# A windowed top-k attention and FFN layer: normalisation and requantisation on other engines, new instruction orders, and a program without loops

**Profile.** One profiled execution on the slowest core, in us unless ns is written; L12 is line 12 of the kernel. 1 busy time (PEld: TensorE's weight loads), 2 busy tenths in 40 slices (PEclk: granted clock), 3 DMA queues, 4 the chain that ended last, 5 costly groups with the idle time before them and its releaser, 6 DMA issues. The chain is left out here.

```text
span 6750.8 us, 219104 instructions
## 1 busy us (share of the span) xinstructions
PE 5629.6 (83%) x60782; PEld 4411.8 (65%) x60782; DVE 5903.9 (87%) x14767; ACT 5058.9 (75%) x13108; POOL 5460.3 (81%) x5729
## 2 busy tenths in 40 slices
PE   4888888888888888888888888888888888888897
PEld 2666666666666666666666666666666666666665
DVE  3889888898888898888898888898888898888987
ACT  2777777777777777777777777777777777777787
POOL 8888888888888888888888888888888888888875
PEclk9999999999999999999999999999999999999999
DMA  2323223322322332323232223233223233222322
GB/s 56 93 88 91 90 87 90 90 90 90 90 87 90 89 90 89 90 88 91 88 91 90 89 88 92 87 91 90 88 89 90 88 91 91 87 90 89 92 81 67
DMA packets 520179, 593.72 MB, mean 88 GB/s; under 512 B 69072, under 2 KB 445104, under 8 KB 518864
## 3 DMA queue, kind: packets, MB, share of 16 engines
q1 hardware_dynamic: 518864, 577.85, 28.4%
HBM read 340.48 MB, written 116.79 MB: 68 GB/s over the span
## 5 line engine op out<-in xcount | busy, mean ns | idle before, releaser
L459 ACT ACTIVATE hq<-hb 128x512 fp8e5<-128x512 f16 x1728 | 1070.8, 622 | 676.8 <-DVE hb L644 676.8
L797 PE MATMUL bank<-sel,nx_u 128*102 128x384 f16 x4608 | 935.0, 350 | 720.9 <-DVE sel L630 468.0
L405 POOL TENSOR_TENSOR z<-y,b2q 128x384 f16<-128x384 f16 x576 | 524.0, 910 | 1022.5 <-ACT y L459 1022.3
L630 DVE TENSOR_TENSOR sel<-iota,pos_t 128x768 f16<-128x768 f16 x1152 | 1284.1, 1153 | 1.2
L797 PEld LDWEIGHTS bank<-sel,nx_u 128*102 128x102 f16 x4608 | 571.5, 134 | 978.9 <-issue 819.3
L413 POOL TENSOR_TENSOR rstd<-var,mhalf 128x8 f32<-128x8 f32 x603 | 996.1, 1652 | 12.9 <-DVE var L688 12.1
L759 PE MATMUL bank<-xg,bilin 102*102 102x128 f32 x6912 | 992.4, 280 | 0.7 <-ACT xg L459 0.7
L644 DVE TENSOR_SCALAR hb<-h,b1q 128x512 f16<-128x512 f16 x1728 | 975.9, 566 | 8.0 <-ACT h L459 8.0
L459 ACT ACTIVATE h<-bank 128x512 f16<-128x512 f32 x1728 | 972.4, 600 | 3.8 <-PE bank L786 0.7
L759 PEld LDWEIGHTS bank<-xg,bilin 102*102 102x102 f32 x6912 | 809.1, 169 | 65.8 <-issue 1.0
L459 ACT ACTIVATE gs<-bank 102x384 f32<-102x384 f32 x1152 | 571.1, 496 | 245.4 <-PE bank L759 245.4
(11 more groups left out here) (91 smaller groups left out, 13907.6 us busy)
## 6 DMA issues: line engine op xcount, KB each, us to landing
pos_b<-pos_scratch SPq DMA_DIRECT2D x1152, 192.0 KB, 3.4
nx_u<-nx SPq DMA_DIRECT2D x576, 204.0 KB, 2.2
xr<-in_x SPq DMA_DIRECT2D x1152, 96.0 KB, 2.4
out<-xr SPq DMA_DIRECT2D x1152, 96.0 KB, 2.2
pos_scratch<-posr SPq DMA_DIRECT2D x72, 48.0 KB, 1.7
w1f<-in_w_t SPq DMA_DIRECT2D x1, 144.0 KB
w2f<-in_w_t SPq DMA_DIRECT2D x1, 144.0 KB
iota<-in_iota SPq DMA_DIRECT2D x1, 96.0 KB
```

The lines of the kernel that those rows point to most:

```text
L459: nc.scalar.activation(dst, src, ACT.Copy, saturate=False if dst.dtype == f8 else None).then_inc(done, 1)
L630: last = V.tensor_tensor(sel[:, w], iota[:].unsqueeze(1).broadcast_to([128, 2, KEEP, HEADS]), ranks.unsqueeze(2).broadcast_to([128, 2, KEE ...
L797: last = T.matmul(bank[k][0:CX, 0:HEADS * KEEP], nx_u[:, n % 2, 2 * k + n // 2, :], sel[:, k, n // 2].rearrange("p j h -> p (j h)"), start ...
```

**Timings so far.**

- time, median of 3 runs: 6750.87 us (6690.13 to 6750.91)
- profiled execution: 6752.97 us, span 6750.8 us
- VectorE (DVE) busy: 5903.9 us, 87%
- TensorE (PE) busy: 5629.6 us, 83%
- GpSimd (POOL) busy: 5460.3 us, 81%
- ScalarE (ACT) busy: 5058.9 us, 75%
- granted TensorE clock, mean: 0.965

**Computes.**

```python
def layer(x):
    # windows of 16 x 16 tokens, 6 heads, the best 64 tokens of each head (token 0 always)
    xw     = windows(_ln_c(x))                          # (1152, 256, 96)
    logits = sigmoid(xw @ Wr)                           # (1152, 256, 6)
    vals, idx = top_k(logits, 64)                       # per window and head
    Q, K, V = split(xw[idx] @ Wqkv)                     # per head
    attn   = softmax(Q @ K.T / 4) @ V * vals
    scat   = zeros.at[idx].add(attn @ Wo)               # back to the tokens
    x = x + unwindow(scat) @ projW.T + projb
    t = _ln_t(x)                                        # second layer norm
    h = relu(q_acc(q_acc(q_mul(t) @ q_mul(W1).T) + q_mul(b1)))
    y = q_acc(q_acc(q_mul(h) @ q_mul(W2).T) + q_mul(b2))
    return x + y
```

**Change tried.**

- The first layer norm's scaling goes from GpSimd (subtract, multiply, multiply to half precision) to ScalarE (four `Identity` activations with scale and bias, and a copy); GpSimd computes the bias -mean x rstd and keeps the low part and the second norm.
- Rounding the hidden layer to 8-bit values goes from three ScalarE copies to one VectorE instruction over 128 x 1536; it works on the bits, viewed as integers, and leaves the values in half precision, so the second FFN product has f16 operands.
- The bias `b2` is added by VectorE instead of GpSimd.
- The order in every queue is new, and some steps move by one slot: the attention product `att` and its scatter to the unit after, the second norm and the FFN one later.
- `nx_u` and `sel` have two buffers; the residual goes to a ring `x2` of its own; SyncE issues rank loads and staging before stores and loads.
- Top-k steps are spread over the slots, with `vals` in two buffers.
- All loops are written out, and all addresses are constants.

```diff
-            with eng.Fori(4, GROUPS - 1) as g:
-                slot(g * GU, "LNPQRABDCE", s=g - 1)
...
+            for z in range(-1, UNITS + LEAD + LAST + 1):
+                slot(z, z % BODY, z // GU)
...
 # GpSimd
-                    nc.gpsimd.tensor_tensor(z16[:], y16[:], b2q[:].unsqueeze(1).broadcast_to([128, 4, C]), ALU.add)\
-                        .then_inc(z_done, 1)
...
-                    nc.gpsimd.tensor_tensor(xn[:], xc[:], scale, ALU.mult).then_inc(xn_done, 1)
-                    nc.gpsimd.tensor_tensor(hi, xc[:], scale, ALU.mult).then_inc(nh_done, 1)
...
+                    nc.gpsimd.tensor_tensor(shift1[:], nmean1[:], rstd[:, 0].unsqueeze(2), ALU.mult).then_inc(shift1_done, 1)
...
 # ScalarE
-                    evac(hq[:, k], hb[:, k], hq_ready)
...
+                    for t in range(4):
+                        last = nc.scalar.activation(xn[:, t, :], xr[:, (k + 1) % BODY, t * C:(t + 1) * C],
+                                                    ACT.Identity, bias=shift1[:, t, :], scale=rstd[:, 0, t:t + 1])
+                    last.then_inc(xn_done, 1)
...
+                    evac(split((k + 1) % BODY, 0), xn[:], nh_done)
...
 # VectorE
-                    for h2 in range(2):
-                        last = V.scalar_tensor_tensor(att[:, :, h2, :], o[:, :, h2, 0:DH], half[:, h2:h2 + 1],
-                                                      gain[:].unsqueeze(2).broadcast_to([128, M6, DH]),
-                                                      ALU.mult, ALU.mult)
+                    V.tensor_tensor(att[:], attn[:, :, :, 0:DH], gain[:].unsqueeze(3).broadcast_to([128, M6, 2, DH]), ALU.mult)\
+                        .then_inc(att_done, 1)
...
+                    V.tensor_tensor(z16[:], y16[:], b2q[:].unsqueeze(1).broadcast_to([128, 4, C]), ALU.add).then_inc(z_done, 1)
...
+                    V.reciprocal(rcp[:], attn[:, :, 0, DH]).then_inc(rcp_done, 1)
...
+                    V.tensor_scalar(hq[:].bitcast(u16), hb[:].bitcast(u16), TO_256, TO_256, ALU.add, ALU.subtract).then_inc(hq_ready, 1)
...
+                    V.tensor_tensor(gain[:], val[:], rcp[:].unsqueeze(2).broadcast_to([128, M6, 2]), ALU.mult).then_inc(gain_done, 1)
```

More of the change, by code:

```diff
@@ L173, in metaformer_layer, with has, is_group, upto @@
             "hq_ready", "y2_done", "y2_evac", "z_done", "out_done"))
-        def at(ring, index, size):
-            return ring[:, bass.ds(index % size, 1)]
+        def has(u):
+            return not isinstance(u, int) or 0 <= u < UNITS
+        def is_group(g):
+            return not isinstance(g, int) or 0 <= g < GROUPS
+        def upto(u):
+            return u if not isinstance(u, int) else min(max(u, 0), UNITS)
+        def split(r, part):
+            return nx[:, r, part, :, 0:C]
         def moments(st):
@@ L320, in slot, with stage @@
[L320 to L333, removed]
-                    for w in range(2):
[L335 to L338, removed]
+            def stage(v, r):
+                for w in range(2):
+                    prior(sp, xg_done[w], v - 1)
+                sp.wait_ge(split_done, v + 1)
+                sp.wait_ge(sig_split, v // GU + 1)
+                sp.dma_start(nx_u[:, r % 2].rearrange("p n t c -> p (n t c)"), nx[:, r].rearrange("p n t c -> p (n t c)"))\
+                    .then_inc(staged[r % 2], 16)
@@ new lines, in _, with slot @@
+            load(0, 0)
+            for u in range(1, LOAD_LEAD):
+                load(u, u)
+            def slot(z, k, g):
+                v, r = z - LEAD + 1, (k - LEAD + 1) % BODY
+                if has(v):
+                    prior(sp, selt_ready, v - PRING + 1)
+                    ranks(v, r)
+                    stage(v, r)
+                e = z - LEAD - 7
+                if has(e):
+                    prior(sp, stored, 32 * e)
+                    sp.wait_ge(out_done, e + 1)
+                    for w in range(2):
+                        sp.dma_start(window_of(out_v, e, w), x2[:, (k - 7) % GU, w * 2 * C:(w + 1) * 2 * C])\
+                            .then_inc(stored, 16)
+                ahead = z + LOAD_LEAD
+                if has(ahead) and has(z):
+                    prior(sp, x2_done, ahead - XRING + 1)
+                    load(ahead, (k + LOAD_LEAD) % XRING)
+                f = g - 2
+                if k % GU == 5 and is_group(f):
@@ new lines, in slot @@
+            def slot(z, k, g):
+                n = z + 1
+                if has(n):
+                    pool.wait_ge(st1_done, n + 1)
+                    prior(pool, shift1_done, n)
+                    nc.gpsimd.tensor_scalar(nmean1[:], moments(st1)[:, :, 1:2], -1.0, None, ALU.mult).then_inc(nmean1_done, 1)
+                n, d = z + 1, z - LEAD - 3
+                if has(n) or has(d):
+                    if has(n):
+                        pool.wait_ge(var1_done, n + 1)
+                        prior(pool, xn_done, n)
+                    if has(d):
+                        pool.wait_ge(var2_done, d + 1)
@@ L434, in slot @@
-                if norm:
-                    pool.wait_ge(rstd_done, z + 2)
-                if "D" in on:
+                    nc.gpsimd.tensor_tensor(xc2[:], x2[:, (k - 3) % GU].rearrange("p (t c) -> p t c", t=4),
+                                            moments(st2)[:, :, 1:2].broadcast_to([128, 4, C]), ALU.subtract).then_inc(xc2_done, 1)
+                e = z - LEAD - 6
+                if has(e):
+                    pool.wait_ge(z_done, e + 1)
+                    nc.gpsimd.tensor_tensor(x2[:, (k - 6) % GU], x2[:, (k - 6) % GU], z16[:].rearrange("p t c -> p (t c)"), ALU.add)\
+                        .then_inc(out_done, 1)
@@ L449, in slot @@
+                if k % GU == 3 and is_group(g - 1):
+                    attach_sigmoids(g - 1, (k // GU - 1) * GU % NRING)
+                if has(n):
+                    pool.wait_ge(xn_done, n + 1)
                     pool.wait_ge(nh_done, n + 1)
-                    pool.wait_ge(xn_done, n + 1)
-                    apart(pool)
-                    nc.gpsimd.tensor_tensor(lo, xn[:], hi, ALU.subtract).then_inc(split_done, 1)
+                    nc.gpsimd.tensor_tensor(split((k + 1) % BODY, 1), xn[:], split((k + 1) % BODY, 0), ALU.subtract).then_inc(split_done, 1)
@@ L502, in slot @@
                     nc.scalar.activation(pr[:], sc[:], ACT.Exp).then_inc(pr_done, 1)
-                if "A" in on:
-                    gathered(1)
-                if "B" in on:
+                i, f = g - 1, g - 2
+                if k % GU == 3 and is_group(i):
+                    act.wait_ge(sigt_done, i + 1)
+                    prior(act, mask_done, i - 1)
+                    evac(vals[:, (k // GU + 1) % 2].rearrange("r (n e) -> r e n", e=2),
+                         bank[3][0:ROWS, 0:TOK].rearrange("r (e n) -> r e n", e=2), vals_ready)
+                if k % GU == 5 and is_group(f):
+                    act.wait_ge(post_done, f + 1)
+                    prior(act, sel_ready, (f - 1) * GU)
+                    evac(pos_t[:, k // GU % 2].rearrange("p w e h -> p e w h"),
+                         bank[3][:, 0:2 * ROWS].rearrange("p (e w h) -> p e w h", e=2, h=HEADS), pos_ready)
+                u = z - LEAD
+                if has(u):
+                    act.wait_ge(xg_done[1], u + 1)
+                    prior(act, s_done, u)
+                    evac(xg[:, :, 3:6], bank[1][0:CX, 0:HEADS * KEEP].rearrange("p (j q a) -> p a q j", a=2, q=PAIRS), xg_evac[1])
+                if has(u):
+                    act.wait_ge(xg_done[0], u + 1)
+                    prior(act, s_done, u)
+                    evac(xg[:, :, 0:3], bank[0][0:CX, 0:HEADS * KEEP].rearrange("p (j q a) -> p a q j", a=2, q=PAIRS), xg_evac[0])
+                c = z - LEAD - 4
+                if has(c):
+                    act.wait_ge(xt2_done, c + 1)
+                    prior(act, h_done[2], c)
+                    evac(xq[:], bank[5][0:C, :], xq_ready)
+                if has(b):
+                    act.wait_ge(sc_done, b + 1)
+                    act.wait_ge(val_done, b + 1)
                     prior(act, o_done, b)
@@ new lines, in slot @@
+                if has(u):
+                    act.wait_ge(g_done[0], u + 1)
+                    prior(act, s_done, u)
+                    evac(gs[:, :, 0:3, 0:KEEP], bank[0][0:CX, 0:HEADS * KEEP].rearrange("p (h w j) -> p w h j", h=3, w=2), g_evac[0])
+                q = z
+                if has(q):
+                    act.wait_ge(xnt_done, q + 1)
+                    prior(act, lgt_done, q)
+                    evac(xnt[:], bank[5][0:C, :], xnt_evac)
+                if has(c):
+                    act.wait_ge(h_done[1], c + 1)
+                    prior(act, hb_done[1], c)
+                    evac(h16[:, 1, :], bank[7][:], h_evac[1])
@@ new lines, in slot @@
+                y = z - LEAD - 2
+                if has(y):
+                    act.wait_ge(at_done, y + 1)
+                    prior(act, y1_done, y)
```

(242 more changed lines are left out.)

549 lines of the change are left out of this document (132 added, 417 removed).

**Effect.** New time over old: 0.8021, so faster.

The changed kernel takes 5402.03 us (median of 4 runs, 5400.48 to 5403.54); the kernel before, with one run more, has a median of 6749.47 us. The ratio of the mean times is 0.8021, 95% interval 0.7977 to 0.8065. The forecast was 6,340 us with a range down to 6,120. Direction right, size wrong: 1,347 us went where 410 were forecast.

A forecast was written before the change was run, and what follows sets the result against it. VectorE was taken to bind: 10.80 - 0.80 - 0.45 + 0.95 = 10.5 us a unit, 10.9 with 0.4 for the group; 576 units are 6,280 us, plus 60 for waits: 6,340 us, between 6,120 and 6,600.

The forecast's parts named there:

- VectorE's instructions cost what they cost before: VectorE's ordinary unit: 10.80 us before, changed only by the waits removed and the work added, giving 10.5 us.
- the sum: VectorE's unit: 10.80 - 0.80 - 0.45 + 0.95 = 10.5 us, with 0.4 us for the group 10.9 us.
- waits of 1.25 us: VectorE's unit: 0.80 us ahead of the reciprocal and perhaps 0.45 us in the small multiplication and merged product go.
- 0.95 us of new work: Added to VectorE's unit: rounding of 1536 half-precision columns, 0.65 us, and the bias addition, about 0.3 us.
- The loops cost their turn: At each group of eight units: about 4 us with nothing to issue, removed by writing out, 0.5 us a unit.
- The wait ahead of the reciprocal goes: VectorE's 0.80 us wait for the TensorE and ScalarE attention chain goes with a late reciprocal and attention product one unit later.
- The small multiplication and the product behind it: On VectorE behind the reciprocal: the wait inside the six-column multiplication and the merged product save perhaps 0.45 us.
- The rounding costs like the comparison of its size: On VectorE: rounding 1536 half-precision columns is priced like the comparison of the same size, 0.65 us.
- The way to slower: VectorE's rounding runs one column at a time, 2.3 us; period 12.5 us, time about 7,250 us; slower given 0.09.
- ScalarE, GpSimd and TensorE do not come to bind: ScalarE loses three 0.62 us squeezes, gains about 1.5 us; GpSimd loses about 3 us; neither binds, nor does TensorE.

**Why the prediction was wrong.**

**The main cause.** VectorE and GpSimd made each other wait inside their instructions, and both parts of the change took such waits off VectorE: its busy time went from 5903.9 us before to 5436.4 with the loops written out and to 4995.7 after, though it got the rounding and the bias addition on top. The gain of 1,347 us has two parts. Writing the loops out, with every place and order as before, took the kernel from 6750.0 to 6004.1 us. From there to 5402.0 us it is the first normalisation off GpSimd together with the new order: with the loops gone GpSimd was busy 95% of the span, afterwards 70%, and TensorE 96%. Neither gains alone, against 6004.1 us: the written-out kernel with the normalisation and the rounding moved but the old order took 6532.3 us; the changed kernel with its old places back took 6814.9 us, and with only the normalisation back on GpSimd 6381.5 us. Each of the three was tried with one place for the moved steps, and the new places and order were not tried with the loops kept.

**VectorE's instructions cost what they cost before (failed, the step that sank the sum).** The forecast took VectorE's unit of 10.80 us, struck out waits of 1.25 us (a unit is one of 576 pieces of the work), added 0.95 us of new work and held the rest fixed. But the rest held waits that look like work. The pair of selections, 2.29 us before, took 1.01 us in the written-out kernel, and the GpSimd subtraction beside it took 1.89 us instead of 0.88: there GpSimd waited and VectorE did not. With the normalisation back on GpSimd and VectorE's queue the same but for one semaphore, VectorE was busy 5707.9 us instead of 4995.7. After, VectorE is busy 8.7 us a unit (4995.7 / 576; 10.2 before), where the sum had a full queue of 10.9. The stretch had been noticed in one small multiplication (0.66 us for six columns) and not looked for in the others.

**The loops cost their turn, 0.5 us a unit (too small by more than half).** The turn was read as 4 us in which TensorE and the others have nothing to issue, for each group. The trace shows that of TensorE alone; VectorE then waited 4.85 us for TensorE ahead of its reciprocal. The loops cost 746 us, 1.3 us a unit. A written-out kernel with a pause of all engines ahead of each group took 6374.8 us, 371 us more than without; a loop of 33 groups that turns once, with all its addresses from registers, took 6324.9 us, 321 us more than written out and 420 us less than with a turn for each group. So the turn is worth some 370 to 420 us, 0.64 to 0.73 us a unit, and behind the one stand read in the trace, TensorE ran for 4 us at the lower level (granted clock 0.50), which the sum left out. The second part, 321 us, was missing from the sum: in the long loop units are mostly 10.8 us again, and the selections long. How it does so is a reading: register instructions stand between VectorE's instructions, so the selection would ask later than GpSimd's subtraction does; the traces do not show it, and which engine's delay counts was not tried.

The Trainium skill, "Runtime: NRT & Kernel Launch", section "Instruction fetch mechanics", says that a taken branch breaks the sequential prefetch and can stall for a fetch. The trace agrees as to the stall, 3.95 us of TensorE at a turn; no run here shows that it is the fetch.

**The wait ahead of the reciprocal goes (right).** 0.80 us before; 17.1 us over 132 units after, 0.13 us. The small multiplication and the product behind it were to give 0.45 us and gave 0.70: 0.66 and 0.54 us before, 0.15 and 0.35 after.

**The rounding costs like the comparison of its size (right).** 0.55 us for 1536 columns, 0.65 forecast; the bias addition 0.35 us, 0.3 forecast. The way to slower, a rounding at one column at a time, 2.3 us, did not come true; its price was read from the stretched pair of selections, which took 1.01 us with the loops written out.

**ScalarE, GpSimd and TensorE do not come to bind (wrong).** GpSimd was to lose about 3 us a unit, and it did (9.5 to 6.5), but the sum booked that as worth nothing. It is worth what VectorE no longer waits. VectorE's work (8.7 us a unit) then falls below TensorE's (9.0) and ScalarE's (8.8); TensorE is the fullest at 96%, with ScalarE at 94% and VectorE at 92%. Which of them holds the unit now was not tried.

**What to carry to other kernels.**

Where VectorE and GpSimd both run on SBUF all the time, a duration in the profile is not a price: compare the same instruction where the other engine stands still, or add up one that got longer with the other's that got shorter, before a busy engine is called the limit. Taking work off an engine with time to spare can then shorten another engine's queue. A loop can cost its turn and also the addresses taken from its registers (here 370 to 420 us and 321 us), and the sum of both is found by writing it out with nothing else changed.

**What had not been expected of the hardware.**

Two VectorE instructions of 128 x 768 half-precision columns took 1.01 us or 2.29 us beside the same GpSimd subtraction, which took 1.89 or 0.88. The start times in the two traces lie equally far apart (0.12 and 0.11 us behind the subtraction's), so the start in the profile does not tell who got through. The reciprocal square root on GpSimd is different: after, it began at 3005.44 us and took 1.82 us, and VectorE's rounding of 1536 columns ran inside it, from 3005.92, in 0.56 us (0.55 on average, where nearly every rounding falls into one). It is not free for GpSimd: its reciprocal square root took 1.99 us on average after, against 1.65 before, when no rounding ran on VectorE.
